# Twelve buffers for raw projection weights, and a new order of the first part of a fused attention and feed-forward kernel

## What was changed

There are twelve buffers for raw weight tiles instead of four; the eight new ones lie in the space of the x tiles 8 to 11, and are first loaded when those tiles are scaled. The last eight folds run in the order 16, 17, 18, ... instead of 16, 20, 17, 21, .... The statistics of the next tile stand ahead of the scaling of the tiles before. The square roots are taken in six lots of 2, 2, 2, 2, 4 and 4 tiles instead of eight of 2, and a square root of a constant stands at the start of ScalarE's program. The events of the first part stand in another order, and GpSimd's first weight load waits for tile 0 of x instead of tile 1.

```diff
--- before.py
+++ after.py
@@ -141,30 +141,39 @@
 EARLY_HT = 3
 
 
+ROOTS = [(0, 2), (2, 2), (4, 2), (6, 2), (8, 4), (12, 4)]
+
+
 def _first():
 
 
-    def read(tiles):
-        return [("S", t) for t in tiles] + [("RT", tiles[0], len(tiles))] + [("N", t) for t in tiles]
-
-    def turn(tiles):
-        return [("T", t) for t in tiles]
+
+    def ev(kind, *tiles):
+        return [(kind, t) for t in tiles]
+
+    def root(b):
+        return [("RT", b)]
+
+    def scaled(b):
+        tt, n = ROOTS[b]
+        return [("RC", b)] + ev("N", *range(tt, tt + n))
 
     def ff(ht, ch):
         return [("ff", ht, ch)]
 
-    out = read([0, 1]) + turn([0]) + read([2, 3]) + turn([1, 2, 3])
-    out += read([4, 5]) + ff(0, 0) + turn([4, 5]) + read([6, 7]) + turn([6, 7])
-    out += ff(0, 1) + ff(1, 0) + ff(1, 1)
-    out += [("w", 0), ("w", 1), ("w", 2), ("w", 3)]
-    out += read([8, 9]) + [("q", 0)] + turn([8, 9]) + read([10, 11]) + [("q", 1)] + turn([10, 11])
-    out += ff(0, 2) + ff(1, 2) + ff(2, 0) + ff(2, 1) + read([12, 13]) + ff(2, 2) + turn([12, 13])
-    out += read([14, 15]) + [("q", 2), ("w", 4)] + turn([14, 15])
-    out += ff(0, 3) + ff(1, 3) + [("w", 5)] + ff(2, 3) + [("w", 6), ("q", 3), ("w", 7)]
-    for n in range(4, 16):
+    out = ev("S", 0, 1) + root(0) + ev("S", 2) + scaled(0) + ev("T", 0, 1)
+    out += ev("S", 3) + root(1) + ev("S", 4) + scaled(1) + ev("T", 2, 3)
+    out += ev("S", 5) + root(2) + ev("S", 6) + scaled(2) + ev("S", 7) + root(3)
+    out += ff(0, 0) + ev("T", 4, 5) + ev("S", 8) + scaled(3) + ev("T", 6, 7) + ev("S", 9)
+    out += ff(0, 1) + ev("S", 10, 11) + ff(1, 0) + root(4) + scaled(4) + ff(1, 1)
+    out += ev("w", 0, 1, 2, 3) + ev("q", 0) + ev("S", 12) + ev("T", 8, 9, 10, 11) + ev("S", 13)
+    out += ev("q", 1) + ev("S", 14, 15) + ff(0, 2) + root(5) + ff(1, 2) + scaled(5) + ff(2, 0)
+    out += ev("T", 12, 13, 14, 15) + ff(2, 1) + ff(2, 2) + ev("q", 2) + ev("w", 4)
+    out += ev("q", 3) + ev("w", 5) + ff(0, 3) + ff(1, 3) + ev("w", 6) + ff(2, 3) + ev("w", 7)
+    for n in range(4, 12):
         out += [("q", n), ("w", 4 + n)]
-        if n >= 12:
-            out += [("w", 8 + n)]
+    for n in range(12, 16):
+        out += [("q", n), ("w", 2 * n - 8), ("w", 2 * n - 7)]
     return out
 
 
@@ -356,7 +365,7 @@
 PROD_NO = {it[1:]: n for n, it in enumerate([it for it in ITEMS if it[0] == "U"])}
 W_NO = {w: n for n, w in enumerate(WEIGHTS)}
 NSLOT = 6
-NRAW = 4
+NRAW = 12
 
 W_DONE = [ITEM_NO[(w[0], w[1], 3)] for w in WEIGHTS]
 
@@ -436,7 +445,8 @@
         xst = [early(1024, F32) for _ in range(4)]
         xst += [vS[:, i * 2048:(i + 1) * 2048].bitcast(F32) for i in range(4)]
         xn = [early(1024, BF16) for _ in range(4)]
-        raw = [early(1024, BF16) for _ in range(NRAW)]
+        raw = [early(1024, BF16) for _ in range(4)]
+        raw += [xst[i].bitcast(BF16)[:, k * 1024:(k + 1) * 1024] for i in range(4) for k in range(2)]
         wp = [early(4096, BF16) for _ in range(3)]
         cos_f = early(2048, F32)
         sins_f = early(2048, F32)
@@ -607,7 +617,7 @@
                                  in_=dram["wcp"][2 * g + hh].rearrange("p (t c) -> p t c", t=4)
                                  ).then_inc(wcp_in[b], 16)
 
-            po.wait_ge(x_in[1], 16)
+            po.wait_ge(x_in[0], 16)
             for n in range(NSLOT):
                 weight(n)
                 if n == 1:
@@ -616,9 +626,13 @@
                 if n == 3:
 
                     po.wait_ge(x_in[7], 16)
-                    for m in range(NRAW):
+                    for m in range(4):
                         raw_tile(m)
                     po.wait_ge(x_in[1], 32)
+
+            po.wait_ge(nrm_v, 12)
+            for m in range(4, NRAW):
+                raw_tile(m)
             nxt = NSLOT
             for e in PLAN:
                 if e[0] == "f" and ITEMS[e[1]][0] == "W" and ITEMS[e[1]][1] + NRAW < 24:
@@ -919,15 +933,15 @@
                 ve.wait_ge(stat_v, 3 * tt + 2)
                 ve.bn_aggr(s[:, 12:14], s[:, 0:12]).then_inc(stat_v, 1)
 
-            def scales(tt, n):
-
-                ve.wait_ge(root_s, tt // 2 + 1)
+            def scales(b):
+                tt, n = ROOTS[b]
+                ve.wait_ge(root_s, b + 1)
                 s = st3[:, tt:tt + n, 14:15]
                 ve.reciprocal(s, s).then_inc(scale_v, 1)
 
             def scale(tt):
                 s = st[:, tt * 16:(tt + 1) * 16]
-                ve.wait_ge(scale_v, tt // 2 + 1)
+                ve.wait_ge(scale_v, 1 + [b for b, (t0, n) in enumerate(ROOTS) if t0 <= tt][-1])
                 if tt >= 4:
                     ve.wait_ge(turn_mm, tt - 3)
                 ve.tensor_scalar(xn[tt % 4], xst[tt % 8], s[:, 12:13], s[:, 14:15],
@@ -1082,8 +1096,8 @@
                     if e[1] == 4:
                         biases()
                     stats(e[1])
-                elif e[0] == "RT":
-                    scales(e[1], e[2])
+                elif e[0] == "RC":
+                    scales(e[1])
                 elif e[0] == "N":
                     scale(e[1])
                 elif e[0] == "Q":
@@ -1130,7 +1144,8 @@
         def scalar_prog(sc):
             st3 = st.rearrange("p (t k) -> p t k", t=NT)
 
-            def roots(tt, n):
+            def roots(b):
+                tt, n = ROOTS[b]
                 sc.wait_ge(stat_v, 3 * (tt + n))
                 sc.activation(st3[:, tt:tt + n, 14:15], st3[:, tt:tt + n, 13:14], AF.Sqrt,
                               bias=cfc("eps")).then_inc(root_s, 1)
@@ -1158,9 +1173,10 @@
                 sc.activation(kT[:, sl], bank(7), AF.Identity).then_inc(ev_67, 1)
 
             sc.wait_ge(cf_in, 32)
+            sc.activation(st[:, 15:16], cfc("eps"), AF.Sqrt)
             for e in PLAN:
                 if e[0] == "RT":
-                    roots(e[1], e[2])
+                    roots(e[1])
                 elif e[0] == "T":
                     turn_read(e[1])
                 elif e[0] == "R":
```

## The computation

```python
xn = _layernorm(x)
# attention
qkv = xn @ c_attn_w.T + c_attn_b                 # 3C columns
q, k, v = heads(split(qkv))
q_lat = q @ q2l_w.T + q2l_b;  k_lat = k @ kv2l_w.T + kv2l_b;  v_lat = v @ kv2l_w.T + kv2l_b
q_lat = rope(q_lat);  k_lat = rope(k_lat)
att = softmax(causal((q_lat @ wqk_w.T + wqk_b) @ k_lat.T * L ** -0.5))
s = ((att @ v_lat) @ l2o_w.T + l2o_b) @ cproj_w.T + cproj_b
# feed-forward
h = silu(xn @ wg.T) * (xn @ wu.T);  g = silu(h @ wd.T)
return x + s * g
```

## Where the time went without the edit

| | |
|---|---|
| time, median of 3 runs | 1016.18 us (1015.78 to 1017.24) |
| profiled execution | 1015.64 us |
| span of the slowest core | 1014.1 us (cores 1008.6 to 1014.1) |
| TensorE busy | 921.2 us (91%) |
| VectorE busy | 627.6 us (62%) |
| ScalarE busy | 473.1 us (47%) |
| granted TensorE clock, mean of the core | 0.974 |

### Its profile

The page is one execution under the profiler, slowest core; times in us unless marked ns, Lnnn a source line. Parts: engine busy times, 40 slices in busy tenths (PEclk is TensorE's granted clock), DMA queues, the critical chain, the costliest instruction groups (busy, mean ns, idle before and its releaser), DMA issues.

```text
span 1014.1 us, 22126 instructions; the slowest of 8 cores (1008.6 to 1014.1 us)
## 1 busy us (share of the span) xinstructions
PE 921.2 (91%) x8364; PEld 396.2 (39%) x8364; DVE 627.6 (62%) x880; ACT 473.1 (47%) x631; POOL 100.9 (10%) x173
## 2 busy tenths in 40 slices
PE   2778897589999999999999998999999999998885
PEld 2334443234444444443343343444444444443332
DVE  5354254248899899998999993332633452347657
ACT  2446332122222222222222225787777778777771
POOL 1100110000000000000000001101201222011000
PEclk9889999789999999999999999999999999999997
DMA  9940732100121222212121211202111153016444
GB/s 235 252 98 11 94 54 41 25 8 2 22 39 26 32 32 30 34 27 37 22 43 22 42 22 23 32 3 33 17 18 33 22 75 47 9 41 191 136 147 158
DMA packets 39447, 56.59 MB, mean 56 GB/s; under 512 B 3248, under 2 KB 23728, under 8 KB 39344
## 3 DMA queue, kind: packets, MB, share of 16 engines
q0 software_dynamic: 18192, 27.62, 19.5%
q1 hardware_dynamic: 21152, 27.55, 8.7%
HBM read 74.39 MB, written 8.39 MB: 82 GB/s over the span
## 4 chain that ended last, share of the span: by engine, by line
PE 79%; DVE 7%; issue 5%; ACT 5%; DMA 2%; DVEq 0%; ACTq 0%; SPq 0%; POOLq 0%
PE PS L657 79%; DVE Lc L1015 2%; DMA hbuf<-wqkv 1%; DVE Dc L1027 1%; ACT pT L1182 1%; DMA hbuf<-x 1%; ACT xnT L1140 1%; DVE hbuf L1058 1%; DVE hbuf L917 1%; DVE hbuf L918 1%; DVE hbuf L933 0%; ACT L1135 0%; ACT xnT L1182 0%; DVE hbuf L1069 0%; ACT L1215 0%
## 5 line engine op out<-in xcount | busy, mean ns | idle before, releaser
L657 PE MATMUL PS<-xnT,ring 128*128 128x512 bf16 x1536 | 363.9, 385 | 9.0 <-ACT xnT L1140 5.6
L991 DVE TENSOR_REDUCE mp<-PS 128x2 f32<-128x1024 f32 (+3 forms) x320 | 325.8, 1060 | 51.7 <-PE PS L657 48.9
L657 PEld LDWEIGHTS PS<-xnT,ring 128*128 128x128 bf16 x1536 | 141.5, 99 | 183.6 <-issue 42.0
L1182 ACT ACTIVATE pT<-PS 128x1024 bf16<-128x1024 f32 (+1 forms) x192 | 180.1, 992 | 36.6 <-PE PS L657 36.1
L657 PE MATMUL PS<-hbuf,ring 128*128 128x512 bf16 x768 | 188.6, 382 | 3.6 <-issue 1.2
L1215 ACT ACTIVATE pT<-PS 128x512 bf16<-128x512 f32 x96 | 57.3, 597 | 139.5 <-PE PS L657 139.4
L1218 ACT ACTIVATE pT<-PS 128x512 bf16<-128x512 f32 x96 | 57.3, 597 | 138.5 <-PE PS L657 137.4
L657 PE MATMUL PS<-qT,kT 32*128 32x256 bf16 (+2 forms) x1280 | 88.6, 280 | 18.6 <-DVE hbuf L1058 7.5
L657 PEld LDWEIGHTS PS<-hbuf,ring 128*128 128x128 bf16 x768 | 65.6, 98 | 90.6 <-issue 30.2
L1027 DVE COPY Dc<-PS 128x512 f32<-128x512 f32 x32 | 22.1, 691 | 116.0 <-PE PS L657 115.7
L657 PE MATMUL PS<-xnT,hbuf 128*128 128x512 bf16 x256 | 65.0, 412 | 5.4 <-ACT hbuf L1147 5.3
(11 more groups left out here) (82 smaller groups left out, 736.6 us busy)
## 6 DMA issues: line engine op xcount, KB each, us to landing
hbuf<-xT SPq DMA_DIRECT2D x32, 256.0 KB, 6.1
out<-hbuf SPq DMA_DIRECT2D x32, 256.0 KB, 2.7
ring<-wg POOLq DMA_DIRECT2D x24, 256.0 KB, 3.7
ring<-wu POOLq DMA_DIRECT2D x24, 256.0 KB, 4.3
hbuf<-wqkv POOLq DMA_DIRECT2D x24, 256.0 KB, 3.9
ring<-wd POOLq DMA_DIRECT2D x24, 256.0 KB, 6.0
hbuf<-x SPq DMA_DIRECT2D x8, 512.0 KB, 11.6
vS<-x SPq DMA_DIRECT2D x8, 512.0 KB, 15.9
```

The lines of the kernel that those rows point to most:

```text
L657: return pe.matmul(out, lhsT, rhs, start=start, stop=stop, skip_group_check=True)
L991: ve.tensor_reduce(mp_buf(t, g)[:, 2 * hp:2 * hp + 2, c], pr[:, :, 0:N], AX.X, ALU.max).then_inc(m_v, 1)
L1182: sc.activation(probs(n)[:, hp * 1024:(hp + 1) * 1024].rearrange("p (h q) -> p h q", h=2)[:, :, 0:N], PS[:, b * 512:(b + 2) * 512].rearran ...
```

## A guess before measuring

The prediction took TensorE, busy 91% of the span, to bound the kernel, with waits to remove only in the first 215 us. Its terms, 24 + 7 = 31 us less, gave 985 us, range 975 to 994.

## Timing with the edit

New time over old: 0.9623, so faster.

The changed kernel takes 977.87 us (median of 4 runs, three of them at 977.2 to 978.1), beside 1015.98 us for the kernel before on the same chip. The ratio is 0.9623, with a 95% interval of 0.9604 to 0.9642: 3.8% or 38 us less. Some runs, here the fourth with 1117.92 us, took 18 to 140 us longer with a lower granted clock on some of the cores, and such runs and such cores are left out of the comparisons.

The account below looks back on a forecast made before the run.

Parts of the forecast that it names:

- the late folds: Last four projection units: TensorE waits 4.48 us four times for raw weights; 21 to 23 us go, 24 with the clock.
- The clock: First two V tiles after the projection: 6.01 us where 16 such matmuls take 3.61; another 2 us recovered.
- The second term, the start: TensorE's waits for normalised and turned tiles at the start: 7 us in all to go, the uncertain term.
- Its first half: Start: statistics ahead of scaling, fourth root ahead of first Silu, fewer table switches take about 4 us.
- the later lots: Later lots of tiles at the start: the same reordering and fewer table switches take 3 to 4 us, some as clock.
- The strongest way to a slower kernel: First 60 us: crowded loads and statistics waiting for a late tile cost over 30 us, giving 1019 us; chance of slower 0.02.

## Afterwards

### Why the prediction was right in its course, and where its sizes were off

**The main cause, the late folds, was as forecast.** The prediction said that the last eight folds, run as 16, 20, 17, 21 and so on over four buffers, make fold 20 wait for a load that starts only when fold 16 is done. A fold multiplies one raw weight tile by the latent matrix; two of them follow each of the last four units, the pairs of head group and chunk of the Q and K projection. The trace before has exactly that chain (start, us, what):

```profile
166.07 0.02 POOLq L626
166.09 0.49 issue
166.57 3.70 DMA hbuf<-wqkv
170.28 0.14 issue
170.41 6.34 PE PS L657 x36
```

GpSimd's queue is released by the fold, needs about half a microsecond to issue, and the load lands 3.70 us later. Four such waits were 17.6 us of TensorE's time, and the granted clock of 161.32 to 213.83 us was 0.80. In the changed kernel there is no such wait, that clock is 1.00, and this part, from the thirteenth unit to the first row maxima, is 26.3 us long instead of 52.5: 26.2 us of the 38.

**Which half of the repair does it the prediction left open; it gave the gain to twelve buffers and folds in order together.** Either one alone is enough. The kernel before with only the folds in order, on four buffers, ran at 0.9735 (0.9707 to 0.9763) of its time; with only the twelve buffers at 0.9736 (0.9692 to 0.9781); and the changed kernel with four buffers again at 0.963, where the whole change has 0.9623. In order, fold 20 stands two units or 9.6 us behind fold 16, and the load of about half a microsecond to issue and 4 us to land fits in between. With twelve buffers it reuses the buffer of fold 8, and even in the old order the load has the time of eight units. The second remedy finds nothing left to do.

**The size of that term was 24 us and measured 26.2.** The new length was taken as the sum of busy times, 3.61 + 1.03 + twice 0.40 = 5.44 us a unit. But the busy times of neighbouring groups overlap: 151.25 + 3.61 ends 0.15 us behind the next start, 154.71. From start to start a unit is 4.78 us (156.03 - 151.25), and the four with the 1.5 us wait ahead of the V projection measured 20.8 us, where the prediction had 21 to 23. The clock gave 2.4 us in the first 16 matmuls of the V projection (6.01 and 3.61 us), where 2 were put down.

**The low clock is part of the price of the waits.** In the kernel before, the 16 matmuls of the three units behind a wait took 4.78, 6.19 and 5.30 us instead of 3.62, which is 5.4 us on top of the 17.6. With the new first part and the old folds on four buffers, the clock was 1.00 from 111.8 to 151.5 us and 0.83 from 151.5 to 202.4 us, where four waits of 4.3 to 4.6 us stand; the three units behind a wait took 4.68 to 5.30 us, and the V projection behind the fourth 5.61 for 3.61. With only the folds in order, and the start as it was, those units took 3.62 us, or 3.40 with one record missing. The Trainium skill's "TensorE: Matmul & The Clock Gate", under "HAM oscillation — how this bites in real kernels", says that a matmul loop whose tiles wait for a DMA is put back to half clock in the wait and starts the next tile cold, each time. This case's trace agrees as to the cause and each of the four places; the loss was 1.1 to 1.7 us a unit and 2.0 us in the V projection in that kernel, less than the 3.6 us that 16 such matmuls would lose at half the clock (an estimate from their 3.62 us), so only part of each ran at 1.2 GHz.

**The second term, the start, was put at 7 us and measured 10.1 at the fifth unit.** With 26.2 us for the late folds and 1.8 us of spread behind them that makes the 38. Its first half was said to be about 4 us for tiles 0 to 7, by statistics ahead of scaling and the fourth root ahead of the first Silu. The second feed-forward item starts at 36.20 instead of 40.20 us, 4.0 us: 0.8 us are there at the second lot of turns (21.73 for 22.50), and 3.6 at the turn of tile 6 (33.41 for 37.01), whose root no longer stands behind Silu reads and a table load. What the early table load, the statistics ahead and the early weight load give each was not measured apart. On the slowest core 0.8 us were given back by the first unit (53.86 for 57.02): the 48 matmuls from 36.20 took 13.21 us, and the unit then took 6.00 us for 3.61 at the full clock, at a granted clock of 0.74 from 30 to 40 us and 0.66 from 50 to 60, where the kernel before had 0.84 and 0.86. In the median of the eight cores nothing is given back: 4.4 us at that item and 4.9 us at the first unit. A root behind a Silu also adds its table switch: the item ahead of the first folds holds them up for 1.07 us (before 0.77).

**The step that failed is the size of the later lots, 3 to 4 us for tiles 8 to 15, which were 6.9.** The prediction gave it to statistics ahead of scaling and fewer switches of tables. What counts most is where the turns stand, the transposes of the scaled tiles. Before, two of the four pairs of turns waited for scaling (1.21 and 1.48 us) and were read by the very next item, which waited 1.46 us for ScalarE's copy, and the clock fell: that item's first 16 matmuls took 4.95 and 5.24 us instead of 3.61.

```profile
68.73 1.33 PE L709 MATMUL PS<-cb_s,hbuf 128*128 128x128 bf16 x16 [1.21 <-DVE hbuf L933]
71.52 4.95 PE L657 MATMUL PS<-xnT,ring 128*128 128x512 bf16 x16 [1.46 <-ACT xnT L1140]
...
98.87 1.33 PE L709 MATMUL PS<-cb_s,hbuf 128*128 128x128 bf16 x16 [1.48 <-DVE hbuf L933]
101.66 5.24 PE L657 MATMUL PS<-xnT,ring 128*128 128x512 bf16 x16 [1.46 <-ACT xnT L1140]
```

In the changed kernel other work stands between a turn and its reader: the item behind the last turn starts without a wait, at 82.30 us, and the 32 matmuls from there take 7.07 us, the full clock. The changed kernel with only its two lots of four turns moved directly ahead of their readers went from 0.9623 to 0.9684 (0.9668 to 0.9699) of the time before, 6.2 us; putting the work on tiles 8 to 15 back, but for the statistics of tiles 8 and 9, cost 6.4 us (0.9686, 0.9652 to 0.9721). By the mean span of the eight cores the two cost 4.5 and 4.7 us, so about a quarter of the 6 us is what falls on the slowest core alone. The place of the turns is nearly all of it by the times, and 4.9 of 6.5 us by the starts of the fifth unit in the traces; how the small rest divides between statistics, lots and table switches was not tried.

**The strongest way to a slower kernel came about in small only.** Transfers crowded into the first 60 us and statistics waiting for a late tile of x were to cost over 30 us there and give 1019 us, which on the forecast of 985 takes 34. VectorE waited for late tiles of x, 0.83 and 1.10 us at 24 and 30 us. The second wait is for tile 8, whose statistics stand ahead of the scaling of tiles 6 and 7: their root was done at 29.8 us, VectorE took its reciprocal at 32.02, and the turn of tile 6 waited 2.48 us. That order of statistics and scaling can cost time where x is late; no run put it back alone. Twelve raw loads, a burst from 52 us on, took a median of 14.4 us to land, and nobody waited for them. The share of the DMA engines is 0.5 from 70 to 80 us and 0.01 from 80 to 90.

Behind the first row maxima nothing changed: 798.5 us beside 800.3, within the spread of cores of either kernel.

### What to carry to other kernels

Before buying buffers, look at the distance between two uses of one buffer in the order of the program: a load that takes 4.2 us from release to landing needs only that much work in between (a burst of twelve took 14.4 us, so look at the load of the queues too), and here swapping the order of eight small items gave 27 us with no memory at all. Put other work of the same engine between a producer that goes round through another engine and its reader; two such places were worth 6 us on the slowest core and 4.5 on the average one. In a sum for TensorE use the distance from start to start of a repeated group, not the sum of its busy times, and add the low clock behind each wait, which here put 7.8 us (5.4 in three units, 2.4 in the V projection) on top of 17.6 us of waits.

### What the runs showed of the hardware that was not expected

The low clock at the start falls differently on cores that do the same work. Of the changed kernel, 48 matmuls from 36.2 us on, first on core 3, the slowest, then on core 2:

```profile
36.20 13.21 PE L671 MATMUL PS<-xnT,ring 128*128 128x512 bf16 x48 [1.41 <-ACT xnT L1155]
```

```profile
36.18 10.52 PE L671 MATMUL PS<-xnT,ring 128*128 128x512 bf16 x48 [1.26 <-ACT xnT L1155]
```

The first unit's 16 matmuls then took 6.00 us on core 3, 5.10 on core 2 and 3.61 on core 4. The first row maxima start at 177.6 us on core 3 and at 173.8 and 173.5 us on cores 2 and 4, and the spans, 976.1, 972.3 and 971.8 us, differ by as much. The time of the slowest core therefore holds about 4 us, nearly all of it clock, that other cores are spared, and a few tenths of a per cent between two kernels can be of this kind.

A switch of ScalarE's table took 1.3 us. ScalarE in order of time around the fifth root of the changed kernel:

```profile
46.72 1.28 ACT L1150 ACT_TABLE_LOAD   x1
48.01 0.30 ACT L1150 ACTIVATE hbuf<-hbuf,cf_s 128x4 f32<-128x4 f32 x1
48.33 1.28 ACT L1231 ACT_TABLE_LOAD   x1
49.63 0.60 ACT L1231 ACTIVATE pT<-PS 128x512 bf16<-128x512 f32 x1
```

The load takes 1.28 us, and the instruction behind it starts 0.01 to 0.02 us after its end; from the end of the root to the next load are 0.02 us. The Trainium skill's "ScalarE: Activation LUTs", under "What ACT_TABLE_LOAD costs", gives the same load and 1.38 us of drain with it, 2.66 us for a switch. The load agrees; no such drain stands in this trace, and the measured 1.3 us decide.
